# TensorE's filling products from the first keys on, left out of an eight-core attention and expert layer

**Profile.** One profiled execution on the slowest core, in us unless ns is written; L12 is line 12 of the kernel. 1 busy time (PEld: TensorE's weight loads), 2 busy tenths in 40 slices (PEclk: granted clock), 3 DMA queues, 4 the chain that ended last, 5 costly groups with the idle time before them and its releaser, 6 DMA issues.

```text
span 106.0 us, 4181 instructions; the slowest of 8 cores (104.0 to 106.0 us)
## 1 busy us (share of the span) xinstructions
PE 95.9 (90%) x1808; PEld 64.4 (61%) x1808; DVE 74.6 (70%) x160; ACT 56.1 (53%) x128; POOL 25.6 (24%) x64
## 2 busy tenths in 40 slices
PE   5949998958888999998999999999999999899991
PEld 3737985734445464543846674754566767678790
DVE  5128479999889899999687876689776300365651
ACT  3200159550165968811889237846989997324110
POOL 7504395996640300100030100100301000303000
PEclk9999999999999999999999999999999999999999
DMA  1981800008929694020000020110100000000001
GB/s 24 249 241 58 303 0 0 3 0 152 106 52 196 141 165 99 9 56 0 0 0 6 0 49 6 25 49 6 31 0 6 0 6 9 0 0 6 0 3 50
DMA packets 12243, 5.59 MB, mean 53 GB/s; under 512 B 11200, under 2 KB 11584, under 8 KB 12224
## 3 DMA queue, kind: packets, MB, share of 16 engines
q1 hardware_dynamic: 11936, 4.53, 24.1%
q10 hardware_dynamic: 288, 0.79, 3.0%
HBM read 2.30 MB, written 0.26 MB: 24 GB/s over the span
## 4 chain that ended last, share of the span: by engine, by line
PE 52%; DVE 31%; DMA 6%; POOL 4%; issue 3%; ACT 1%; POOLq 0%; DVEq 0%
DVE top_p L1050 14%; PE ps L1320 13%; PE ps L1289 9%; DVE low_top L1052 8%; PE ps L1406 8%; DMA x_sb<-x 6%; PE ps L1260 4%; PE ps L1418 4%; POOL rstd L712 2%; DVE tok L1015 2%; PE ps L1399 2%; PE ps L1161 1%; PE ps L1384 1%; PE ps L1364 1%; PE ps L1347 1%
## 5 line engine op out<-in xcount | busy, mean ns | idle before, releaser
L890 ACT ACTIVATE prob<-ps 128x512 f32<-128x512 f32 (+2 forms) x80 | 39.5, 561 | 15.2 <-PE ps L1299 10.7
L1050 DVE TENSOR_REDUCE top_p<-ps 128x2 f32<-128x1024 f32 (+3 forms) x32 | 31.2, 1020 | 3.9 <-PE ps L1268 3.2
L1320 PE MATMUL ps<-prob,v_all 128*9 128x128 f32 (+3 forms) x480 | 22.9, 295 | 0.0
L1260 PE MATMUL ps<-rows 48*64 48x512 bf16 (+3 forms) x192 | 15.8, 338 | 2.3 <-DVE top_p L1050 0.7
L1289 PE MATMUL ps<-rows_m,rows 50*64 50x128 bf16 (+3 forms) x480 | 16.3, 233 | 0.6 <-DVE low_top L1052 0.4
L1161 PE MATMUL ps<-still 128*128 128x256 bf16 x98 | 14.6, 296 | 1.2 <-DVE still L934 1.2
L1289 PEld LDWEIGHTS ps<-rows_m,rows 50*64 50x64 bf16 x480 | 9.2, 106 | 8.5 <-ACT prob L890 2.5
L1052 DVE TENSOR_REDUCE low_top<-ps 128x2 f32<-128x256 f32 (+3 forms) x16 | 12.4, 818 | 0.9 <-PE ps L1268 0.9
L1320 PEld LDWEIGHTS ps<-prob,v_all 128*9 128x9 f32 x480 | 9.4, 89 | 5.6 <-issue 2.1
L1161 PEld LDWEIGHTS ps<-still 128*128 128x128 bf16 x98 | 9.8, 107 | 3.9 <-DVE still L934 1.2
L792 POOL CAST tok<-low_top 128x8 bf16<-128x8 f32 (+1 forms) x10 | 2.1, 212 | 39.3 <-DVE low_top L1060 32.4
(11 more groups left out here) (126 smaller groups left out, 129.1 us busy)
## 6 DMA issues: line engine op xcount, KB each, us to landing
expert_f<-experts SPq DMA_DIRECT2D x1, 768.0 KB, 4.4
x_sb<-x ACTq DMA_DIRECT2D x1, 512.0 KB, 8.1
front_f<-front SPq DMA_DIRECT2D x1, 384.0 KB, 6.3
table_f<-table SPq DMA_DIRECT2D x1, 329.0 KB, 7.9
x_sb<-x ACTq DMA_DIRECT2D x1, 256.0 KB, 6.5
out<-y SPq DMA_DIRECT2D x1, 128.0 KB, 1.7
out<-y SPq DMA_DIRECT2D x2, 64.0 KB, 1.6
rows<-tok SPq DMA_TRANSPOSE x6, 5.6
```

Source lines behind the costliest of these rows:

```text
L890: a_.activation(prob[:, i % NB, r, 0:2 * cols], ps[:, PLACE["load", i][r], 0:2 * cols], ACT.Exp, scale=SCALE).then_inc(done[signal(e)], 1)
L1050: v.tensor_reduce(top_p[:, n, :, j, a], scores, AX.X, ALU.max).then_inc(done[signal(e)], 1)
L1260: last = mm(ps[half:half + Q, to[r], 0:keys], query_rows(held, n)[:, j, half:half + Q], key_rows(held, u, KB * a, keys // P)[:, :, s, :], ...
L1320: last = mm(ps[32 * g:32 * g + VCOLS, BANK_V, q0:q0 + cols], v_all[:, j, u * GH + g, :], prob[:, i % NB, r, at + s * cols:at + (s + 1) * c ...
```

**Old kernel.**

- time, median of 3 runs: 108.48 us (107.72 to 109.37)
- the profiled execution: 107.74 us; span of its slowest core 106.0 us
- spans of the 8 cores: 104.0 to 106.0 us, granted clock 0.999 to 1.0
- busy: PE, DVE, ACT, POOL: 95.9, 74.6, 56.1, 25.6 us
- filling products (line 1161): 98, busy 14.6 us
- chain that ended last: PE 52%, DVE 31%, DMA 6%, POOL 4%, issue 3%
- first products of "keys": 8.96 us
- last piece of the chain on DVE: 103.69 us

**Reference program.**

```
x: 4 x 1024 x 128, 16 heads of 8, 8 experts of width 64
x = x + attn(layernorm(x))
    q, k, v = h @ W.T + b;  scores = q.k / sqrt(8), causal mask
    out = softmax(scores) @ v;  out @ Wo.T + bo
x = x + ffn(layernorm(x))
    logits = x @ gate_w.T; sel = argmax; rw = sigmoid(max)
    for e in 8 experts:
        xs = x * (rw * (sel == e))
        out += (xs @ w_up[e].T) * silu(xs @ w_gate[e].T) @ w_down[e].T
```

**Patch.** Entries of TensorE's list that are fillings are emitted only until the first "keys" entry has been met. The wait inside such an entry, for the copy out of the bank that fillings write, is left out as well.

```diff
             keep_busy(WARM_START, into=0, start=True)
             pe.wait_ge(sums_set, 1)
+            started = False
             for e in ORDERS["pe"]:
                 if e[0] == "busy":
-                    if e[2]:
-                        after(pe, "gather", *PARTS[e[2] - 1])
-                    keep_busy(e[1])
+                    if not started:
+                        keep_busy(e[1])
                 else:
+                    started = started or e[0] == "keys"
                     if e in PLACE:
                         room(e)
                     stages[e[0]](e)
```

**Predicted.** The prediction took the kernel as bound by VectorE from about 18 to 50 us and by TensorE behind that. It summed 108.5 + 1.5 (half-speed PE) - 0.3 (direct gain) = 109.7 us, range 108.0 to 112.0.

**Effect.** New time over old: 1.0181, so slower.

The kernel with the change takes 110.04 us, the median of 4 runs (109.68 to 110.72), against 108.10 us of the kernel before beside it. The ratio is 1.0181, with a 95% interval of 1.0103 to 1.0259: slower by 1.96 us, and the interval reaches to both sides of 2%.

A forecast was written before the change was run, and what follows sets the result against it.

The forecast's parts named there:

- Idle fillings save nothing between 15 and 28 us: About 47 fillings there: hardly any of their time is on the path; from 20 to 24 us PE fills while awaiting DVE.
- The clock falls near 20 us and stays low past 25 us: Without fillings PE falls back to half speed near 20 us and recovers some microseconds after 25.
- 3 to 6 us of dense work at half speed, 1 to 2 us lost: After the fall, 3 to 6 us of dense PE work slows; half is hidden by idle PE or VectorE, 1 to 2 us lost.
- 110.7 us or more: Slower verdict: needs a slow spell reaching past 32 us or a second one in the tail; slower by over 2%, chance 0.33.
- 0.1 to 0.4 us gained directly: Direct gain from removed fillings: about 0.1 us at the end, at most 0.1 us twice more in the tail.
- the hidden tile that these need is ready only at 102.42: At the end, four fillings begin at 102.16 us, next products at 102.60; their tile's readiness leaves about 0.1 us to gain.
- 47 between 15 and 28 us and 14 between 92 and 103 us: Count of the fillings the change removes, about 47 and 14 in these stretches, some 8.5 us of PE time.
- +1.5 and -0.3: Terms of the sum, in us: 1.5 added for PE at half speed, 0.3 taken off for the direct gain.
- 108.5 us: Starting time for the kernel before the change, to which the forecast added its loss and gain.

**Why the forecast of a small loss held, and which of its terms missed.**

The kernel went from 108.1 to 110.0 us (ratio 1.0181, 1.0103 to 1.0259), because TensorE, without the fillings, dropped to half its clock, on all cores from about 20 to 34 us and on some again behind 50 us. In the profile before, the mean granted clock was 0.999 to 1.0 on all cores; after, 0.921 to 0.937. With the 47 fillings between 15 and 28 us alone put back the stretch up to the first attention product was again 32.9 us, where the change made it 34.5, and the kernel took 108.25 us (ratio 1.0025).

- **Idle fillings save nothing between 15 and 28 us: right.** VectorE is busy for all 10 us from 18 to 28 us before, and for 9.9 of them after, on the slowest core of each.
- **The clock falls near 20 us and stays low past 25 us: right.** It was at 0.50 for 13.7 us on every core, on the slowest from 23.3 to 36.9 us, on the others from 18.9 to 21.5 us on. The Trainium skill, "TensorE: Matmul & The Clock Gate", section "What's actually happening", has two rates, 1.2 GHz when little is done and 2.4 GHz when much is; the trace agrees, with 1.00 and 0.50.
- **3 to 6 us of dense work at half speed, 1 to 2 us lost: right on average, a little low on the slowest core.** The first stretch grew by 1.6 us on the mean of eight cores and by 2.1 us on the core that ended last (32.9 to 35.0). The beginning of the spell costs almost nothing: with 17 fillings put back the clock fell about 5 us later, came back about when it does with the change, and the stretch was 34.4 us all the same. Fillings that come when the clock is already low pay little: with only the late 19 of the 47 put back the clock was back at 24.6 to 28.8 us in place of 32.6 to 36.9, but 2.9 us of fillings at half speed stood in the chain of waits of one core, the stretch was still 34.1 us, and with a second spell on two cores the kernel took 110.1 us.
- **110.7 us or more would need a spell that reaches past 32 us, or a second one in the tail: such a spell came, but was not enough.** On all eight cores the clock was low until 32.6 us or later, and the first stretch lost no more than the 1.6 us above. In the tail there was none.
- **0.1 to 0.4 us gained directly: mis-sized, it was 0.55 us.** The step that failed is "the hidden tile that these need is ready only at 102.42". The eight down products behind the last four fillings need two hidden tiles; the first four products need the one that was ready at 101.09 us. The fillings stood in front of ready work, and the chain of waits of the kernel before had listed them with 0.44 us. From the first of the last products to the last y it was 2.42 us before and 1.99 us after; the other 0.1 us came earlier in the tail. With the tail's fillings alone left out the last stretch went from 11.1 to 10.6 us on every core, and the kernel to a ratio of 0.9949 (0.9922 to 0.9976).
- **Missed: a third place.** The forecast counted "47 between 15 and 28 us and 14 between 92 and 103 us" and took 28 to 92 us as untouched. The list holds two more fillings near 48 us. Without them some cores dropped again, for about 3 us behind 50 us, just when the fp32 products of the first feed begin: 1.5 to 1.8 us on 2 of 8 cores in the profile after. Leaving out these two as well as the tail's took the ratio from 0.9949 to 1.0025, 0.8 us; putting them back into the changed kernel took it from 1.0181 to 1.0107, also 0.8 us. No idle time of TensorE ahead of the fall was over 0.4 us, and the three microseconds ahead of it were 0.90, 0.67 and 0.61 us busy on one of the two cores. The Trainium skill, "TensorE: Matmul & The Clock Gate", section "A second HAM failure mode: psum-queue depth-cycling", tells of frequent short idle times between groups of products with which the clock changes back and forth; the trace agrees in that the clock fell with short idle times alone before it, but here it fell once, for 3.4 us, and on only 2 of 8 cores with the same idle times.

The sum by the runs, from ratios: -0.55 us (tail), +0.8 us (two near 48 us), +1.7 us (47 of the middle, 1.0181 over 1.0025), together 1.96 us. Each step starts where the one before ends, so that they must add up; but the middle comes out at 1.7 us a second time, from other runs: with the two near 48 us kept, the ratio is 1.0107 without the middle's 47 and 0.9949 with them. The forecast's 109.7 us had +1.5 and -0.3, 1.2 us in all against the 1.96 measured. The two errors, a gain too small and a second loss left out, partly cancelled, and that the forecast time still came out within 0.4 us of the measured one is in part luck: the forecast started from 108.5 us, and the kernel before took 108.1 beside the changed one.

That the middle's loss comes from the clock and not from order or pacing rests on this: the 47 entries put back with 16 columns each left the clock falling and gave 1.0153; put back in full they held it on seven of eight cores and gave 1.0025. Narrow fillings are also shorter, so that pacing by time is left over. Against it stand cores of one execution, which run the same instructions: with all 47 in place, on two occasions one core was at half clock for 3.4 us near 25 us, and its first stretch took 33.5 us, where the others took 32.7 to 32.9. What stays open is why some cores fell behind 50 us and others did not, and where the spells lay in the executions that were not profiled: in the one profiled of the kernel without the two fillings no core fell behind 50 us, so that its 0.8 us comes from the second spell is inferred, though with the two put back into the changed kernel the second spell was absent on all eight cores of the profile.

**What to carry to other kernels.**

Judge a filling product by what stands behind it in its engine's queue, not by the tile that arrives last: if any of the next products is ready, the filling delays it. Before leaving fillings out, go through the whole list of the engine, also entries of one or two, and ask for each what dense work follows; the fall is cheap where another engine is the limit and dear some microseconds later. Fillings must come before the clock falls; after that they run at half speed and hold up the work: here 19 of them then gave back 0.4 of 1.6 us in their stretch.

**What the runs showed of the hardware that was not expected.**

- Coming back takes long even under load: on the core that ended last, TensorE was busy without a gap from 30.8 us on, at a clock of 0.50, and got 1.00 only at 36.9 us. Many of its products there were narrow ones that use 48 to 50 of the 128 rows, and fp32 ones with 9 columns of weights.
- A clock at 1.00 is fragile in a stretch that looks busy: 0.61 to 0.90 us of each microsecond, and two filling products decided it: with them in that place none of 8 cores fell behind 50 us in three profiles (the kernel before, the same without the tail's fillings, and the change with the two put back), without them 0, 0, 2, 2 and 4 of 8 in five. The idle times ahead of that place were the same on all eight cores of the changed kernel, and 2 of them fell.
- The windows show a granted clock of 1.00 where nothing is recorded. On core 2 of the kernel before, the fillings start 0.21 us apart until 4.4 us and 0.11 us apart from 4.6 us on, and the first record of that core's clock, 1.00, begins at 4.5 us; on the eight cores it begins at 4.5 to 6.7 us. So the 1.00 shown for the first microseconds is no measurement, and the spacing of equal products is one.
